# Another order for block 0's key and query DMAs, the first loads and a few turns

## The diff under test

The stack first issues the DMAs that read only the high half, then waits for the low one. The condition is loaded ahead of x, its tanh is ScalarE's first work, ahead of regrouping the query weights, and other first loads change places. VectorE takes the first modulations ahead of the second block's moments and the other modulations between the maxima; GpSimd clears the first query buffer after the first inverse root; TensorE drops four keep-warm matmuls ahead of the first scores.

```diff
         def stack(b, p):
+            def keys(part):
+                sp.dma_start(dense[part * GROUP:(part + 1) * GROUP, p, :, :].bitcast(F32),
+                             halves[:, OF[part][1], :].bitcast(F32)).then_inc(s_stack, 16)
+
+            def queries(part):
+                for n in range(QUAD):
+                    if b or n < QUAD - SHARE:
+                        query_rows(sp, p, part, OF[part][0], n, s_stack)
+
             after(sp, s_hi, b)
-            after(sp, s_lo, b)
             after(sp, s_zero, p)
             after(sp, s_S, b - 2, 12)
             after(sp, s_ST, b - 2, 12)
-            for part, (of_q, of_k) in enumerate(OF):
-                sp.dma_start(dense[part * GROUP:(part + 1) * GROUP, p, :, :].bitcast(F32),
-                             halves[:, of_k, :].bitcast(F32)).then_inc(s_stack, 16)
-                for n in range(QUAD):
-                    if b or n < QUAD - SHARE:
-                        query_rows(sp, p, part, of_q, n, s_stack)
+            keys(0)
+            queries(0)
+            keys(1)
+            queries(2)
+            after(sp, s_lo, b)
+            queries(1)
+            keys(2)
...
-            (load(0), 0, (2,)),
+            (load(0), 0, (-1,)),
             (load(1), 0, (1,)),
             (load(2), 0, (0,)),
-            (load(3), 0, (6,)),
+            (load(3), 0, (4,)),
             (load(4), 0, (11,)),
-            (load(5), 0, (9,)),
+            (load(5), 0, (10.5,)),
             (load(6), 0, (3,)),
-            (load(7), 0, (8,)),
-            (load(8), 0, (5,)),
+            (load(7), 0, (5.5,)),
+            (load(8), 0, (6.8,)),
...
-            (load(14), 0, (4,)),
-            (load_rope(0, in_rope), 0, (7,)),
+            (load(14), 0, (6.5,)),
+            (load_rope(0, in_rope), 0, (5,)),
...
-            (stay_warm, 0, (..., 31, 33, 34, 35, 36, 37, 38, 39, 48, ...)),
+            (stay_warm, 0, (..., 31, 33, 34, 35, 48, ...)),
@@ def vector(dve):
-            (first_modulations, 0, (5,)),
+            (first_modulations, 0, (3.5,)),
-            (modulations, 0, (15,)),
+            (modulations, 0, (20.5,)),
@@ def gpsimd(pool):
-            (clear, 0, (0, 3,)),
+            (clear, 0, (1.5, 3,)),
@@ def scalar(act):
         def stack_too(b, p):
             after(act, s_hi, b)
-            after(act, s_lo, b)
             after(act, s_zero, p)
-            for part, (of_q, _) in enumerate(OF):
+            for part in (0, 2, 1):
+                if part == 1:
+                    after(act, s_lo, b)
                 for n in range(QUAD - SHARE, QUAD):
-                    query_rows(act, p, part, of_q, n, s_stack_too)
+                    query_rows(act, p, part, OF[part][0], n, s_stack_too)
...
-            (regroup, 0, (0, 3,)),
+            (regroup, 0, (1.2, 3,)),
```

More of the change, by code:

```diff
@@ L565, in tensor @@
             (y_t, 0, (159, 170, 224, 262,)),
-            (stay_warm, 0, (0, 1, 2, 3, 4, 5, 6, 7, 8, 9, 10, 11, 12, 14, 17, 18, 21, 22, 24, 25, 27, 31, 33, 34, 35, 36, 37, 38, 39, 48, 49, 51, 58, 59, 65, 67, 71, 75, 76, 85, 92, 99, 100, 111, 116, 131, 141, 147, 194, 201, 208, 231, 235, 238, 250, 254, 263, 266, 267, 270, 272, 275, 281, 286, 293, 295, 300, 303, 306, 307, 310, 313, 319,)),
+            (stay_warm, 0, (0, 1, 2, 3, 4, 5, 6, 7, 8, 9, 10, 11, 12, 14, 17, 18, 21, 22, 24, 25, 27, 31, 33, 34, 35, 48, 49, 51, 58, 59, 65, 67, 71, 75, 76, 85, 92, 99, 100, 111, 116, 131, 141, 147, 194, 201, 208, 231, 235, 238, 250, 254, 263, 266, 267, 270, 272, 275, 281, 286, 293, 295, 300, 303, 306, 307, 310, 313, 319,)),
         )
```

## The computation

```python
mod = (silu(c) @ wmod).reshape(32, 6, 1, 128)     # c: condition, 32 x 128
sa, ca, ga, sb, cb, gb = ...                      # gates ga, gb kept away from 0
h = layernorm(x) * (1 + ca) + sa                  # x: 32 x 256 x 128
x = x + ga * attention(h)    # 16 heads of 8, rope on q and k, window of 128, softmax in float32
...                          # experts, a gated recurrence, two layers of local attention
```

## Where the time went without the edit

| | before |
|---|---|
| median of 3 runs | 389.67 us |
| the profiled execution: time, span of its slowest core | 390.43 us, 388.7 us |
| spans of the 8 cores | 384.2 to 388.7 us |
| busy PE, DVE, ACT, POOL | 87%, 67%, 66%, 54% |
| granted TensorE clock, 0-10, 10-20, 20-30, 30-40, 40-50 us | 0.96, 0.70, 0.64, 0.85, 1.00 |
| chain that ended last, by engine | PE 52%, DVE 17%, POOL 11%, issue 10%, ACT 5%, DMA 3% |

### Its profile

One profiled execution on the slowest core, in us unless ns is written; L12 is line 12 of the kernel. 1 busy time (PEld: TensorE's weight loads), 2 busy tenths in 40 slices (PEclk: granted clock), 3 DMA queues, 4 the chain that ended last, 5 costly groups with the idle time before them and its releaser, 6 DMA issues.

```text
span 388.7 us, 8470 instructions; the slowest of 8 cores (384.2 to 388.7 us)
## 1 busy us (share of the span) xinstructions
PE 336.9 (87%) x2971; PEld 251.0 (65%) x2971; DVE 260.7 (67%) x648; ACT 255.9 (66%) x635; POOL 208.6 (54%) x238
## 2 busy tenths in 40 slices
PE   6789989888999989867578699999987789899995
PEld 2375556555776656545355477788975566688884
DVE  5444446547765666678799989653699988863365
ACT  2203544445667678788769899997554678988642
POOL 4631252443353625335586987936268879763320
PEclk9668999999999999898789899999999989999999
DMA  6443102001000910000100160111010140021001
GB/s 121 131 83 91 68 18 72 13 21 63 3 1 6 262 46 0 3 0 13 67 6 11 42 186 8 42 30 51 15 68 15 40 110 3 3 43 41 3 2 54
DMA packets 17105, 18.03 MB, mean 46 GB/s; under 512 B 3886, under 2 KB 13736, under 8 KB 17064
## 3 DMA queue, kind: packets, MB, share of 16 engines
q1 hardware_dynamic: 16824, 17.30, 16.2%
q10 hardware_dynamic: 240, 0.20, 0.3%
HBM read 7.46 MB, written 0.52 MB: 21 GB/s over the span
## 4 chain that ended last, share of the span: by engine, by line
PE 52%; DVE 17%; POOL 11%; issue 10%; ACT 5%; DMA 3%; SPq 0%; DVEq 0%; POOLq 0%; ACTq 0%
PE bank L1786 5%; PE bank L1867 3%; PE bank L1974 3%; PE bank L1923 3%; PE bank L464 2%; PE bank L1884 2%; POOL l_probs L2242 2%; PE bank L1837 2%; PE bank L1908 2%; POOL l_qk L2227 2%; PE bank L1985 2%; PE bank L485 2%; PE bank L114 2%; PE bank L175 2%; DVE l_ra L2089 2%
## 5 line engine op out<-in xcount | busy, mean ns | idle before, releaser
L753 POOL TENSOR_SCALAR_AFFINE_SELECT a_probs<-a_probs 128x512 f32<-128x512 f32 x48 | 29.8, 643 | 39.8 <-ACT a_probs L839 39.7
L2332 ACT ACTIVATE l_probs<-bank,l_negm 128x128 f32<-128x128 f32 x128 | 45.4, 382 | 2.3 <-DVE l_negm L2122 2.2
L2227 POOL TENSOR_TENSOR l_qk<-l_ra,l_rb 128x512 f32<-128x512 f32 x32 | 40.9, 1281 | 9.9 <-DVE l_rb L2093 9.6
L670 DVE TENSOR_REDUCE a_negm<-bank 128x2 fp32r<-128x512 f32 (+1 forms) x48 | 32.2, 687 | 20.8 <-PE bank L420 11.8
L2242 POOL TENSOR_TENSOR l_probs<-l_probs,l_rec 128x512 f32<-128x512 f32 x32 | 34.9, 1102 | 14.6 <-DVE l_rec L2129 14.5
L1786 PE MATMUL bank<-l_wsplit,l_hsplit 128*128 128x512 f32 x96 | 33.3, 461 | 9.6 <-POOL l_hsplit L2220 5.3
L2235 POOL TENSOR_TENSOR l_qk<-l_qk,l_rn 128x512 f32<-128x512 f32 x32 | 33.4, 1062 | 5.6 <-DVE l_rn L2106 5.2
L839 ACT ACTIVATE a_probs<-bank 128x512 f32<-128x512 f32 x48 | 26.9, 595 | 8.3 <-PE bank L464 7.4
L114 PE MATMUL bank<-still 128*128 128x512 bf16 x73 | 28.1, 455 | 1.3 <-DVE still L696 1.3
L2122 DVE TENSOR_REDUCE l_negm<-bank 128x4 f32<-128x512 f32 x32 | 20.8, 682 | 11.7 <-PE bank L1867 11.7
L2332 ACT ACTIVATION_READ_ACCUMULATOR l_probs<-bank,l_negm 128x1 f32 x128 | 28.3, 221 | 0.0
(11 more groups left out here) (270 smaller groups left out, 938.2 us busy)
## 6 DMA issues: line engine op xcount, KB each, us to landing
l_hv<-l_hsplit SPq DMA_DIRECT2D x8, 256.0 KB, 2.3
l_ve<-l_v SPq DMA_DIRECT2D x8, 256.0 KB, 3.2
a_k_dense<-a_qk_halves SPq DMA_DIRECT2D x12, 128.0 KB
l_wqkv<-in_wqkv SPq DMA_DIRECT2D x2, 768.0 KB, 6.4
a_q_apart<-a_qk_halves SPq DMA_DIRECT2D x42, 32.0 KB
l_hs<-l_h SPq DMA_DIRECT2D x8, 128.0 KB, 2.0
l_ve<-l_v SPq DMA_DIRECT2D x8, 128.0 KB, 3.3
l_w<-in_w SPq DMA_DIRECT2D x2, 341.0 KB, 5.1
```

The costliest lines, as they stand in the source:

```text
L670: nc.vector.tensor_reduce(negm[:, p, h:h + n, 0 if k == 0 else 1], sbank[at % 2][:, :].rearrange("p (h k) -> p h k", h=n), axis=AX_X, op=A ...
L753: nc.gpsimd.affine_select(heads, heads, [[0, QUAD], [later, P]], ALU.is_ge, 0.0, base=0, channel_multiplier=-later).then_inc(s_keep, 1)
L2227: nc.gpsimd.tensor_tensor(qk[:, p, c, :, :], ra[:, c % 2, :, :], rb[:, c % 2, :, :], ALU.add).then_inc(s_sum, 1)
L2332: last = nc.scalar.activation(probs[:, c, k, :], sbank[c % 2][:, k * P:(k + 1) * P], ACT.Exp, bias=negm[:, p, c, k:k + 1], accum_out=rsum[ ...
```

## On the chip

New time over old: 1.0052, so slower.

The changed kernel takes 391.63 us (median of 20 runs, 389.48 to 398.33) against 389.66 us for the kernel before (20 runs): the ratio is 1.0052, with a 95% interval of 1.0032 to 1.0071. It is 2.0 us slower, where 1.2 us faster was forecast. Disturbed runs are left out of the ratio, not of the medians.

The account below looks back on a forecast made before the run. The prediction took one chain crossing every engine, not a full engine, as the bound. Its terms, -1.1 - 1.7 + 1.3 + 0.3 = -1.2 us, carried to the end gave 388.5 us, range 385.7 to 390.2 us.

Parts of the forecast that it names:

- the first normalising comes 1.1 us earlier: VectorE's first normalising, at 8.44 us before, comes at about 7.3 us; all that follows gains 1.1 us and no more.
- of GpSimd's clears only the end of the second one counts: GpSimd's second clear (3.51 us) ends close to where the sum of the rotated terms begins, limiting the gain to 1.1 us.
- VectorE's modulations between the maxima: VectorE's modulations, formerly at 28.32 to 29.64 us in idle time, go between maxima on the chain: about 1.3 us lost.
- The reordered stack gives little by itself: Ahead of the first scores: TensorE's modulations, projection and keep-warm matmuls, not the stack's DMAs, set when the scores start.
- these would end some 3 us sooner: The stack's DMAs, issued by SyncE until 26.74 us before, end some 3 us sooner with the new order.
- Four keep-warm matmuls fewer: TensorE ahead of the first scores: four matmuls taken out give 4 x 0.426 = 1.7 us.
- The price of 0.426 us: Time of each keep-warm matmul ahead of the first scores, at the lower of TensorE's two clocks.
- The 0.3 us: Loss if fewer keep-warm matmuls keep TensorE's clock low into the first scores: some 0.3 us.
- The strongest way to the other side: TensorE's clock stays lower through the first six scores: some 2.5 us more, ending at 391.0 us; no separate chance given.

## Afterwards

### Why the prediction was wrong

The kernel became slower because two turns of the change cost about 2 us each (GpSimd's first clear 2.3 to 2.5 us, VectorE's modulations 1.9 to 2.2 us), and the rest of the change gives back only 2.4 us. With GpSimd's clear put back to its first turn alone the kernel took 388.89 us (ratio to the kernel before 0.9987), with VectorE's modulations put back ahead of the maxima alone 388.90 us (0.9996), with both put back 386.92 us (0.9938), against 391.63 us (1.0052) with neither.

- **The step that failed: the first normalising comes 1.1 us earlier, and of GpSimd's clears only the end of the second one counts.** The normalising did start early, at 6.97 to 7.27 us, where 7.3 us was forecast. But its two instructions took 3.56 us on every core, in place of 0.60 us, because GpSimd's first clear (3.51 us) now began 0.09 us ahead of it, and VectorE's instruction ended only with the clear. ScalarE's first modulated activation came at 11.32 us (median of the cores) in place of 10.17 us; with the clear put back it came at 8.01 us. The forecast put a price on GpSimd's own queue and none on the engine beside it. The clear moved by itself in the kernel before cost 0.78% (389.58 to 392.13 us), about as much as the whole change (0.52%, the intervals overlap). This is the cost that the sum lacked.
- **What holds VectorE.** While the clear ran, a VectorE instruction that scales 128 columns took 3497 ns (344 ns in the median of its line), and one of 8 columns 2.44 us (0.17 us). Scalar_tensor_tensor instructions on VectorE were not held: two rotations took 0.88 us under the second clear (14.35 us, the clear 12.78 to 16.29 us) and 0.87 us after it. The kernel before already shows such a hold: its second pair of normalising instructions took 1.54 us in place of 0.60 us where a sum on GpSimd lay across it (16.91 to 18.20 us), and the two ended within 0.1 us of each other. The Trainium skill says in SBUF — State Buffer, section "Who interferes with whom", that VectorE's tensor_scalar can run in a mode that takes the pair of ports it shares with GpSimd, and that whichever starts first keeps the pair for its whole instruction while the other fully blocks. The trace agrees: the clear started 0.09 us ahead of the normalising, which ended with it. That the shared ports are the reason is the page's account; the runs here show only the hold and its length.
- **VectorE's modulations between the maxima: about 1.3 us given back.** Right in mechanism, too small in size. They held VectorE for 1.46 us (34.55 to 36.01 us), and with them put back the seventh maximum came 1.2 us earlier. In the time they are worth more, 2.2 or 1.9 us by the two pairs of ratios, with intervals of 0.2% on each ratio; whether the excess is more than their width stays open.
- **The reordered stack gives little by itself.** Right: with that order alone the kernel before took 389.51 us, ratio 0.9995 (0.9974 to 1.0016). TensorE's turns ahead of the first scores end later than the stack's DMAs. That these would end some 3 us sooner was too much: SyncE had issued the last one 2.4 us sooner with the order alone and 1.0 us sooner in the changed kernel (medians of the cores), whose first high half was itself 0.9 us later.
- **Four keep-warm matmuls fewer: 1.7 us, less some 0.3 us for a clock that may stay low into the first scores.** Near at the first maximum, and too large in the time: with the four put back the first maximum came 1.4 us later, the seventh 1.2 us, and the time was 0.4 us longer (392.04 us; by the ratios 0.7 us, with overlapping intervals). The price of 0.426 us held on most cores: the seven matmuls of the kernel before took 2.9 to 3.2 us on seven of eight. The 0.3 us was too small: with four fewer, the first turn of scores took 1.31 us on five of eight cores, where the kernel before needed 0.75 us on seven, and the stretch from the first turn to the fourth grew from 2.2 to 2.8 us.
- **The strongest way to the other side: the clock stays low through six scores, 391.0 us.** On no core of the changed kernel's profiled execution did it: the fourth turn of scores took 0.74 to 0.75 us on all eight, as in the kernel before. It did on two of eight cores of the profiled execution with the modulations put back, where the seventh maximum came at 39.6 and 39.8 us, against 37.0 to 37.9 us on five others. That the time came out near 391.0 us is chance: putting the matmuls back did not help, and the two turns account for it.
- **What the rest of the change is worth.** Without the two costly turns the changed kernel is 0.62% faster than the kernel before, about 2.4 us (0.41 to 0.83%). The terms of the forecast other than the modulations came to -2.5 us (-1.1, -1.7 and +0.3), so the sum was near with the price of the clear left out; but that is partly luck, since the first activation then came 2.2 us earlier in place of 1.1 and the matmuls gave less than 1.7 us. How the 2.4 us divide between the loads, the tanh's turn and the other turns was not tried.

Not settled: the prices in time (1.9 to 2.5 us each) are larger than what stands at the first added residual in the profiled executions (1.2 us for the modulations, 0.8 us for the clear). The mean span of a core, over many more executions, fell by 1.7 us with the modulations put back and by 1.8 us with the clear put back. The stretches at the lower clock fall differently on each core of each execution, and eight cores of one execution are a small sample; how much of the excess the clock makes was not tried.

### What to carry to other kernels

When an operation of GpSimd is moved, look at which VectorE instructions it will lie on: a 3.5 us clear that was free while the loads were on their way cost more than 2 us when it moved by one turn. The trace of before can show what such a hold looks like: here a VectorE instruction far above the median of its line, which ended with one of GpSimd. Work that nothing waits for soon, like the modulations here, belongs where the trace shows that its engine idles, and not between steps of the chain. And read TensorE's times on several cores: the 20 matmuls of the modulations took 4.27 us on the slowest core of the kernel before and 2.29 to 2.59 us on six others, by the clock that each had there.

### What was not expected of the hardware

A VectorE instruction of 8 columns can take 2.44 us in place of 0.17 us, with nothing in its own waits to show it: the trace books the time as busy. VectorE looked busier for it (7.35 us of the first 10 us on core 3 of the changed kernel, against 5.95 us on core 1 of the kernel before) with fewer instructions done (18 against 25). GpSimd's clear took 3.51 us in every place, so of the two engines only VectorE lost by it.
